# A recommendation model's forward pass: parts of 256 samples in place of 512, written out without engine loops

## The diff under test

A part is 256 samples, so there are eight of them, and each goes through t1 to t4 by itself. The bottom network keeps its 512 columns, but loads its strips for each 512 anew. All steps are written out, where three later parts were a loop. A tile's pair products are two steps (one for each unit of PSUM) placed before different strips, where they were one; flips and pairs stand before the strips 3 to 6 and 10 to 13 of the 14 of t2, t3 and t4. Gathers take their indices from `row_of` directly. On ScalarE and VectorE a result is drained first and the next strip split after it, where the split came first. The sigmoid's table is called for once at the start as well.

```diff
-CHUNK = 512
-PARTS = [(0, HALF), (HALF, HALF)] + [(c * CHUNK, CHUNK) for c in range(1, CHUNKS)]
+CHUNK = 256
+PARTS = [(c * CHUNK, CHUNK) for c in range(B // CHUNK)]
+WIDE = 512
+WIDE_PARTS = [(q * WIDE, WIDE) for q in range(B // WIDE)]
...
-REGROUPS = [list(range(a, b)) for a, b in zip([0, 4, 8, 11, 14, 17, 20, 23], [4, 8, 11, 14, 17, 20, 23, 26])]
+REGROUPS = [list(range(i, min(i + 4, CATS))) for i in range(0, CATS, 4)]
...
+def bottom(q):
+
+    part = WIDE_PARTS[q]
+    return [("spread", part, m) for m in range(4)] + strips_of(part, "d2", "df")
...
 def features(part, k):
-    return [("flip", part, k, 0), ("flip", part, k, 1), ("pair", part, k)]
+    return [("flip", part, k, 0), ("flip", part, k, 1), ("pair", part, k, 0), ("pair", part, k, 1)]
...
+FEATURES_AT = ((3, 4, 5, 6), (10, 11, 12, 13))
+
+
+def mixed(part, following):
+    strips = strips_of(part, "t2", "t3", "t4")
     before = {n: [] for n in range(len(strips))}
-    for k, n in enumerate(features_at):
-        for more, s in enumerate(features(following, k)):
-            before[n + more].append(s)
+    for k, places in enumerate(FEATURES_AT):
+        for n, s in zip(places, features(following, k)):
+            before[n].append(s)
     out = []
     for n, s in enumerate(strips):
         out += before[n] + [s]
-
     out += [("regroup", following, 0), ("out", part), ("regroup", following, 1)]
     return out + stacks(following) + strips_of(following, "t1")
...
+STEPS = (bottom(0) + bottom(1) + features(PARTS[0], 0) + bottom(2) + bottom(3) + features(PARTS[0], 1)
+         + regroups(PARTS[0]) + stacks(PARTS[0]) + strips_of(PARTS[0], "t1"))
+for one, following in zip(PARTS, PARTS[1:]):
+    STEPS += mixed(one, following)
+STEPS += strips_of(PARTS[-1], "t2", "t3", "t4") + [("out", PARTS[-1])]
...
-FEATURES_AT = (0, 4, 8, 11)
...
-                nc.gpsimd.tensor_copy(tile_rows[:, k, :], row_of[:, t, :]).then_inc(rows_set, 1)
-                pool.wait_ge(rows_set, copies)
-
-                pool.sem_inc(rows_seen, 1)
...
-                        gathered[:, k, c, :], None, table,
-                        bass.IndirectOffsetOnAxis(tile_rows[:, k, c:c + 1], 0)).then_inc(gather_in[k], 16)
...
+                        gathered[:, t % SLOTS, c, :], None, table,
+                        bass.IndirectOffsetOnAxis(row_of[:, t, c:c + 1], 0)).then_inc(gather_in[t % SLOTS], 16)
...
+            nc.scalar.activation(y[0:1, 0:1], bo_s[0:1, 0:1], ACT.Sigmoid)
...
+            for at, step in enumerate(STEPS):
+                kind, now = step[0], SO_FAR[at]
+                number = now["acc"]
+                if COUNTS[at]["acc"]:
+                    act.wait_ge(acc_done, number + 1)
+                if kind in ("spread", "strip", "again", "stack"):
+                    height, parts, plain, column = acc_target(step)
+                    slot, width = number % ACCS, step[1][1]
+                    source = acc[0:height, slot, 0:width]
...
+                        if number >= ACCS:
+                            act.wait_ge(low_y, splits_by(number - ACCS))
+                        nc.scalar.activation(whole[0:height, slot, 0:width], source, func, bias=b)
+                        nc.scalar.activation(parts[0], source, func, bias=b).then_inc(acc_read, 1)
...
+                if strips_ahead(at) and SO_FAR[at + 1]["strip"] + 1 < len(STRIPS):
+
+                    split_strip(SO_FAR[at + 1]["strip"] + 1)
```

More of the change, by code:

```diff
@@ L51 @@
 TOGETHER = {"d2": 2, "df": 1, "t1": 2, "t2": 1, "t3": 1, "t4": 1}
[L55 to L61, removed]
 def strips_of(part, *layers):
@@ L95, in mixed @@
     return out + stacks(following) + strips_of(following, "t1")
[L98 to L103, removed]
+STEPS = (bottom(0) + bottom(1) + features(PARTS[0], 0) + bottom(2) + bottom(3) + features(PARTS[0], 1)
[3 more added lines that the diff above has]
+STEPS += strips_of(PARTS[-1], "t2", "t3", "t4") + [("out", PARTS[-1])]
 HALVES = {"flip": (range(0, 4), range(4, len(FLIPS))), "regroup": (range(0, 4), range(4, len(REGROUPS)))}
+KINDS = ("acc", "split", "strip", "bank", "unit", "tile", "dense")
 def counts(step):
@@ L117, in counts @@
             "bank": len(HALVES[kind][step[-1]]) if kind in HALVES else 0,
-            "unit": UNITS if kind == "pair" else 0, "tile": int(kind == "flip" and step[-1] == 1),
+            "unit": int(kind == "pair"), "tile": int(kind == "flip" and step[-1] == 1),
             "dense": int(kind == "dense")}
[L122 to L130, removed]
@@ L133 @@
[L133 to L153, removed]
@@ L179, in blocks_of @@
[L179 to L191, removed]
+COUNTS = [counts(s) for s in STEPS]
+SO_FAR = [{k: sum(c[k] for c in COUNTS[:n]) for k in KINDS} for n in range(len(STEPS) + 1)]
+TOTAL = SO_FAR[-1]
@@ L192, in splits_since, with splits_by, made_at @@
+ACC_STEPS = [n for n, c in enumerate(COUNTS) if c["acc"]]
+STRIPS = [s for s in STEPS if s[0] == "strip"]
+def splits_by(acc):
+    return SO_FAR[ACC_STEPS[acc] + 1]["split"]
+def made_at(at, k):
+    _, part, layer, _ = STEPS[at]
+    for n in range(at - 1, -1, -1):
+        s = STEPS[n]
+        if s[1] != part:
+            continue
         made = None
@@ L194, in splits_since, with upto, strips_ahead, blocks_of @@
             made = ("h1", s[2])
+        elif s[0] == "stack":
+            made = ("x", s[2])
         elif s[0] in ("strip", "again"):
             made = (LAYERS[s[2]][1], s[3])
[L197 to L205, removed]
+        if made == (LAYERS[layer][0], k):
+            return SO_FAR[n + 1]["split"]
+def upto(number, odd):
+    return (number + (not odd)) // 2
+def strips_ahead(at):
+    after = [s[0] for s in STEPS[at + 1:] if s[0] in ("strip", "again")]
+    return STEPS[at][0] in ("strip", "again") and after[:1] != ["again"]
+def blocks_of(number):
+    layer = STRIPS[number][2]
+    return len(LAYERS[layer][2]) * TOGETHER[layer]
 def dlrm(nc, xT, idx, table, ident, w1, w, biases, wo, bo, out):
@@ L283, in dlrm @@
         regions = {"x": x, "h1": h1, "h2": h2}
+        wide_regions = {n: regions[n][:].rearrange("p a (k o) w -> p a k (o w)", o=WIDE // CHUNK) for n in ("h1", "h2")}
         feats_flat = feats[:].rearrange("p g s j -> p (g s j)")
@@ L286, in dlrm, with columns, blocks_in, acc_target @@
         products = [unit[:, u, 0:UNIT * CATS].rearrange("p (g i) -> p g i", i=CATS) for u in range(2)]
-        wrapped = prods[:, 0:TILES, :]
+        kept_rows = prods[:, 0:TILES, :]
         block = ctx.enter_context(nc.Block())
[L290 to L305, removed]
+        def columns(step):
+            return slice(step[1][0], step[1][0] + step[1][1])
+        def blocks_in(step, region):
+            return (wide_regions if step[1][1] == WIDE else regions)[region]
+        def acc_target(step):
             if step[0] == "spread":
-                return P, [h1[:, a, place(step, "h1", step[2]), :] for a in range(2)], None, step[2]
+                return P, [wide_regions["h1"][:, a, step[2], :] for a in range(2)], None, step[2]
             if step[0] == "stack":
                 n = PAIR_BLOCKS[step[2]][1]
-                return n, [x[0:n, a, step[2], inside(step)] for a in range(2)], None, None
+                return n, [x[0:n, a, step[2], :] for a in range(2)], None, None
             _, dst, _, _, first = LAYERS[step[2]]
@@ L314, in acc_target, with dense_made, bank_copies @@
             if dst == "dense":
-                return P, None, dense[:, columns(step, p)], first
+                return P, None, dense[:, columns(step)], first
             if dst == "h4":
[L317 to L324, removed]
+                return P, None, h4[:, m, :], first + m
+            return P, [blocks_in(step, dst)[:, a, m, :] for a in range(2)], None, first + m
+        def dense_made(part):
+            n = max(n for n, s in enumerate(STEPS)
+                    if s[0] in ("strip", "again") and s[2] == "df" and s[1][0] <= part[0])
+            return SO_FAR[n + 1]["acc"]
+        def bank_copies(kind, n, slot):
             if kind == "flip":
@@ L329, in bank_copies @@
                          bank[:, slot, 0:m * P].rearrange("p (c s g) -> p c s g", c=m, s=S))]
-            groups = part[1] // S
+            groups = CHUNK // S
             return [(rows[0:groups, :, FIRST_PAIR[i]:FIRST_PAIR[i] + CATS - i],
@@ L346, in _ @@
                 sp.dma_start(wide_x_raw[32 * q:32 * q + CONT], xT).then_inc(wide_in, 16)
[L348 to L352, removed]
+            sp.wait_ge(raw_zeroed, 2)
+            for number, (_, _, layer, m) in enumerate(STRIPS):
+                slot = number % 2
+                if number >= 2:
+                    sp.wait_ge(low_w, number - 1)
                 cols = slice(m * P, (m + TOGETHER[layer]) * P)
@@ L367, in load_strip @@
                     sp.sem_inc(raw_in[slot], 16)
[L369 to L379, removed]
+            sp.wait_ge(acc_read, TOTAL["acc"])
             sp.dma_start(out.rearrange("b o -> o b"), y[:]).then_inc(y_out, 16)
@@ L415, in _ @@
```

(210 more changed lines are left out.)

188 lines of the change are left out of this document (20 added, 168 removed).

## The program it belongs to

```python
N_CAT, N_CONT, E, VOCAB, B = 26, 13, 128, 12500, 2048
DENSE_DIMS = [512, 256]; TOP_DIMS = [1024, 1024, 512, 256]
fm = emb_table[jnp.arange(N_CAT)[None, :], cat_idx]
h = jax.nn.relu(dense_x @ Wd1 + bd1)
h = jax.nn.relu(h @ Wd2 + bd2)
dense = jax.nn.relu(h @ Wdf + bdf)
Z = jnp.concatenate([fm, dense[:, None, :]], axis=1)
S = jnp.einsum('bie,bje->bij', Z, Z)
iu, ju = np.triu_indices(N_CAT + 1, k=1)
x = jnp.concatenate([S[:, iu, ju], dense], axis=-1)
x = jax.nn.relu(x @ Wt1 + bt1)
x = jax.nn.relu(x @ Wt2 + bt2)
x = jax.nn.relu(x @ Wt3 + bt3)
x = jax.nn.relu(x @ Wt4 + bt4)
return jax.nn.sigmoid(x @ Wo + bo)
```

## Where the time went without the edit

| | |
|---|---|
| time, median of 3 | 705.73 us (700.22 to 707.59) |
| the profiled execution's own time, its span | 703.72 us, 701.5 us |
| busy PE, weight loads, DVE, ACT, POOL | 581.9, 472.9, 257.6, 302.7, 422.4 us |
| granted TensorE clock, mean | 0.925 |
| moved by DMA | 67.51 MB, of it gathers 27.29 MB and mainly weights 39.15 MB |
| DMA engines busy | gathers 25.0%, weights 19.0% of 16 engines' span |
| matmuls of strips | 1848 (L618) |

### Its profile

The page is one execution under the profiler, slowest core; times in us unless marked ns, Lnnn a source line. Parts: engine busy times, 40 slices in busy tenths (PEclk is TensorE's granted clock), DMA queues, the critical chain, the costliest instruction groups (busy, mean ns, idle before and its releaser), DMA issues.

```text
span 701.5 us, 15846 instructions
## 1 busy us (share of the span) xinstructions
PE 581.9 (83%) x6582; PEld 472.9 (67%) x6582; DVE 257.6 (37%) x384; ACT 302.7 (43%) x484; POOL 422.4 (60%) x437
## 2 busy tenths in 40 slices
PE   0777865448989887789989898889898988899997
PEld 0464655347877775657778787677787876688885
DVE  7443433223524223234435243334342423443331
ACT  2545633323725233244535243456352524554333
POOL 6777777777777777777757777777677720000000
PEclk9995997867999989799999999999999989999999
DMA  5443443534655544454645554546454521133330
GB/s 114 87 105 55 92 64 78 133 52 55 168 111 121 100 108 81 80 138 79 142 97 112 108 122 95 111 107 141 106 110 110 126 65 58 59 91 91 90 90 0
DMA packets 81188, 67.51 MB, mean 96 GB/s; under 512 B 9743, under 2 KB 74363, under 8 KB 81071
## 3 DMA queue, kind: packets, MB, share of 16 engines
q0 software_dynamic: 13312, 27.29, 25.0%
q1 hardware_dynamic: 67378, 39.15, 19.0%
q10 hardware_dynamic: 434, 0.08, 0.1%
HBM read 66.47 MB, written 0.01 MB: 95 GB/s over the span
## 4 chain that ended last, share of the span: by engine, by line
PE 53%; POOL 29%; issue 15%; ACT 1%; DMA 1%; DVE 1%; POOLq 0%; ACTq 0%
PE acc L618 43%; POOL gathered L394 29%; PE unit L665 4%; PE bank L648 4%; PE acc L628 1%; PE acc L677 1%; DMA gathered<-table,tile_rows 0%; ACT h L534 0%; DMA cat<-idx 0%; POOL tile_rows L389 0%; DVE x L463 0%; ACT x L536 0%; ACT rows L552 0%; ACT y L544 0%; ACT strip L511 0%
## 5 line engine op out<-in xcount | busy, mean ns | idle before, releaser
L394 POOL DMA_INDIRECT gathered<-table,tile_rows x416 | 417.3, 1003 | 135.0 <-issue 121.6
L618 PE MATMUL acc<-h,strip 128*128 128x512 f32 x1368 | 339.3, 407 | 3.2 <-ACT h L542 2.6
L618 PEld LDWEIGHTS acc<-h,strip 128*128 128x128 f32 x1368 | 265.6, 197 | 62.8 <-ACT h L542 4.5
L447 DVE TENSOR_TENSOR strip<-raw,strip 128x1024 fp32r<-128x1024 f32 (+1 forms) x80 | 92.4, 1156 | 298.4 <-ACT strip L511 288.7
L511 ACT ACTIVATE strip<-raw 128x1024 fp32r<-128x1024 f32 (+1 forms) x80 | 79.9, 1000 | 225.3 <-PE acc L618 223.9
L618 PE MATMUL acc<-x,strip 128*128 128x512 f32 (+1 forms) x480 | 95.8, 360 | 2.1 <-ACT h L542 2.1
L463 DVE TENSOR_TENSOR h<-whole,h 128x512 fp32r<-128x512 f32 (+1 forms) x112 | 72.8, 653 | 65.3 <-ACT h L542 65.3
L618 PEld LDWEIGHTS acc<-x,strip 128*128 128x128 f32 x480 | 80.8, 198 | 15.6 <-ACT h L542 2.9
L648 PE MATMUL bank<-eye,gathered 128*128 128x128 f32 x416 | 58.1, 297 | 38.1 <-DMA gathered<-table,tile_rows 33.8
L541 ACT ACTIVATE whole<-acc,bias 128x512 f32<-128x512 f32 (+1 forms) x112 | 72.7, 649 | 34.7 <-PE acc L618 32.5
L665 PE MATMUL unit<-feats 128*27 128x26 f32 x4096 | 54.4, 195 | 39.8 <-issue 32.1
(11 more groups left out here) (35 smaller groups left out, 103.0 us busy)
## 6 DMA issues: line engine op xcount, KB each, us to landing
raw<-w_t SPq DMA_DIRECT2D x116, 256.0 KB
gathered<-table,tile_rows POOLq DMA_INDIRECT x416
raw<-w_t SPq DMA_DIRECT2D x36, 128.0 KB
raw<-w_t SPq DMA_DIRECT2D x20, 95.0 KB
raw<-w_d SPq DMA_DIRECT2D x4, 256.0 KB
feats<-xT SPq DMA_DIRECT2D x4, 104.0 KB
raw<-w_df SPq DMA_DIRECT2D x4, 64.0 KB
cat<-idx SPq DMA_DIRECT2D x1, 208.0 KB, 2.7
```

Of the source, the lines that this page charges most:

```text
L394: nc.gpsimd.indirect_dma_start(gathered[:, k, c, :], None, table, bass.IndirectOffsetOnAxis(tile_rows[:, k, c:c + 1], 0)).then_inc(gather_ ...
L447: nc.vector.tensor_tensor(strip[:, slot, 1, 0:blocks, :], raw[:, slot, 0:blocks, :], strip[:, slot, 0, 0:blocks, :].bitcast(F32), ALU.subtract
L618: last_mm = nc.tensor.matmul(acc[:, slot, 0:width], strip[0:height, w_slot, a, k * together + m % together, :], region[0:height, b, place( ...
```

## Forecast, written ahead of the run

It took TensorE's chain of waits as the bound from 285 us on: 113 us start + 7 x 86 us periods + 47 us for the last three layers = 762 us; with 13 us of stalls, 775 us, range 730 to 830.

## On the chip

Run time went up by 2.3%.

The kernel became slower, by 2.3%: 724.08 us, median of 10 runs (714.25 to 728.82), against 705.52 us (700.22 to 712.07); ratio 1.0226, 95% interval 1.0171 to 1.028. The ratio is taken over the executions in the fast state alone and is therefore smaller than the quotient of the medians, 1.026. The direction was forecast; 775 us with a range from 730 us up was not reached. The profiled execution took 723.99 us, its span is 722.2 us, the mean granted clock 0.955.

The account below looks back on a forecast made before the run.

Parts of the forecast that it names:

- Matmuls on 256 columns take 57% of the time of those on 512: Top-layer strips on TensorE: 24 matmuls on 256 columns take 3.13 us (130 ns each), on 512 columns 5.47 us (228 ns).
- the 49 us: Top-layer matmuls over the whole kernel: 375 us before, 424 us after, added on the path.
- A period, from one part's t1 to the next, needs 53 us for strips, 16 for flips and pair products and 17 for the part's own work, 86 us: Each later 256-sample part on TensorE: 53 + 16 + 17 = 86 us, counted seven times.
- The 17 us: Fixed work of each part (regroup, stacks, output, turns of layers), taken from a 512-sample period and kept whole per 256-sample part.
- A strip split only after the drain stalls TensorE, 13 us: ScalarE and VectorE between strips: drain and split take 3.22 us against TensorE's 3.13 us per strip; 13 us added.
- The doubled weight transfers stay hidden: Weight transfers double, but with DMA engines about half busy before the change they add no time.
- The start up to the end of the first t1 takes 113 us: Opening stretch, through the first part's t1: 113 us, with the first top-layer matmuls already at 100.0 us before the change.
- Gathers off the path: GpSimd's gathers, about 1.25 us apart, need 65 us per part, under the 86 us period, so they stay hidden.
- The way to faster, a part's fixed costs halved, 74 us per part: Rival: each part's fixed 17 us halves and split pair products hide issue pauses; about 690 us; chance of faster 0.07.

## Looking back

### Why the kernel became slower, and why the prediction was wrong

The main cause of the slowdown: every weight strip is fetched again for 256 columns, and a strip is then used up faster than it can be replaced. With the transfers left out, the kernel after took 689.7 us in place of 724.1, 34 us less (30 by the ratios to the kernel before, timed beside each); with parts of 512 samples and all the other changes leaving them out gained nothing (687.7 against 685.9 us). Without transfers, then, parts of 256 and of 512 samples differ by 2 us; with them, by 38. The second cause: narrower matmuls. Made in halves of 256 columns in the kernel before, and nothing else, they cost 26 us (729.3 against 703.5 us). That is 60 us; the kernel lost only 19, since two gains stand against them. With parts of 512 samples and all the other changes the kernel took 685.9 us, 18 us under the one before. And with half as many tiles wanted before t1 can start, TensorE no longer waits for gathers: it did so for 33.8 us in the kernel before and for 42.3 us in that one, and in no part of the kernel after.

From 685.9 us to the kernel after it is 38 us. The transfers make 34 of it, the narrower matmuls 26, and the work that each part brings (regroup, stacks, output: 14.3 against 8.3 us per 512 samples, four times) about 24, an estimate from the traces; the waits for gathers take 42 off. That is +42 us beside 38 measured. The terms overlap, and no run takes the gathers' waits or the parts' own work by itself.

Point by point:

- **Matmuls on 256 columns take 57% of the time of those on 512 (right as a rate, mis-sized in the sum).** They took 124.6 to 130 ns against 228 ns. But the 49 us that the prediction added for them came from setting the best 512-column rate against the 256-column one. In the kernel before, per 512 samples from 318 us on, 408 matmuls took 98.9 us, 242 ns each: the granted clock was 0.93 in the t1 at 318 us, and 0.88 in the 12.3 us at 393.5 us, against 1.00 at 363 us, where 48 took 11.0 us. After, they took 105.6 us for 816. Per 512 samples that is 6.7 us, not the 13 of the prediction (2 x 53 - 93); halving the matmuls and nothing else measured 26 us for the whole.
- **A period, from one part's t1 to the next, needs 53 us for strips, 16 for flips and pair products and 17 for the part's own work, 86 us (wrong: the step that failed).** Measured, in the six periods from 187.5 us: 52.8 for the strips, 15.0 for flips and pair products, 7.2 for the rest of the part, 3.8 of idle time before strips; a period of 78.7, and 78.2 over all seven. The 17 us were the remainder of a 142.6 us period after 93 us for its matmuls at their best rate. Only 9.1 us of that remainder was work done once per part (regroup, stacks, output); most of the rest was the strips' slower matmuls (98.9 us in place of 93), which go with the samples, not with the part. Carried in full into each part, it made the term 9.8 us too large (17 against 7.2), 69 us over seven periods; the idle time before strips, 3.8 us a part, which the prediction had at nothing here, gave 26 us of it back. The seven periods came out 55 us too long, the whole 51 us.
- **A strip split only after the drain stalls TensorE, 13 us (wrong).** With the next strip split before the drain again, as in the kernel before, and nothing else changed, the kernel took 722.9 us against 724.1. The sum of 3.22 us for drain and split follows from its rows, but the turn of a raw buffer, with the transfer in it, was longer. The strips did wait; the order of these steps wasn't what made them.
- **The doubled weight transfers stay hidden (wrong: 34 us).** They were judged by the engines' average share, about half. At 193 to 201 GB/s and a share of 0.77 to 0.82 around the turn from t1 to t2 the engines were still not full; the chain of waits shows the time of one turn of a raw buffer (transfer 4.05 to 6.22 us, then the splits on ScalarE and VectorE, 2.3 us) that two buffers couldn't cover at 3.1 us per strip. The Trainium skill, DMA: Bandwidth & Descriptors, in the section on the anatomy of one DMA, gives a fixed cost of about 2 us beside one that grows with the bytes, fitted on the path of transfers issued from GpSimd; for the 512 KB of a strip taken as one transfer its fit would be 3.2 us, as an estimate. These transfers, two of 256 KB each issued from SyncE beside gathers, took longer. This error had the other sign, and hid part of the first.
- **The start up to the end of the first t1 takes 113 us (13 us too short).** It ended at 126.1 us, as the first t1 began at 112.2 and not 100.0 us. In the trace the bottom network took longer before each of the first two tiles: the first flip began at 47.4 us in place of 43.6, and from the second bottom stretch (61.2 us, before 56.0) to the next flip it was 30.4 us in place of 25.8. No run isolates that.
- **Gathers off the path (right).** They were on it until 285 us before and are not after. The gain of the halved parts there (33.8 us of waits) was in the sum only through its absolute times, not seen as one.
- **The way to faster, a part's fixed costs halved, 74 us per part (its size came true only without transfers):** there the periods were 74.0 us and the whole took 689.7.

The Trainium skill, TensorE: Matmul & The Clock Gate, section on the back-to-back issue gap, gives N / 2.4 + 2.5 ns for isolated matmuls at the high clock: 109 ns at 256 columns, 216 at 512. These pairs of weight load and matmul took 124.6 and 228 ns, about 15 and 12 ns more. The measured pair, and not the formula, is what the 26 us follow from.

### What to carry to other kernels

When a tile is halved, split the old period into what goes with the data and what goes with the tile before carrying a remainder over; a remainder found with best-case rates holds slow work of the first kind. For a streamed operand, compare the whole turn of its buffer (release, issue, transfer, conversion) divided by the number of buffers with the time that one piece is used; average DMA share doesn't answer that. And a smaller first piece can pay for itself by ending waits for a slow producer, as the gathers here.

### What was not expected of the hardware

- Transfers of a 512 KB strip on SyncE's queue took from 3.93 to 6.22 us in the chain of waits, at an average DMA share of 0.61 between 187 and 660 us. A busy share well under 1 went with transfer times that differed by half from one strip to the next.
- Halving the columns of a matmul left 55% of its time (124.6 against 228 ns, both at a granted clock of 1.00), so two halves cost 21 ns more than the whole; each matmul comes with a weight load, whose own record is 194 ns long on average, overlapped.
- TensorE's pauses with no wait behind them, up to 3.2 us long before or within the pair products (2.6 in the kernel before), are in every kernel here, written out or looped. With 128 of the small matmuls between two strips in place of 256 they add up to less (15.3 us in the kernel after, 32.1 before). At parts of 512 samples, with all else equal, they add up to 18.0 against 24.2 us, and the medians differ by 2 us of 686.
